# A two-input scan for the lead prefix sums, delta made on GpSimd, and a new interleaving of the lead steps

### What does this kernel compute?

```python
x_dbl = einsum('bld,ed->ble', x, W_xproj)          # x: layer-normed, (4, 1024, 512)
delta = softplus(einsum('blr,dr->bld', x_dbl[..., :64], W_dt) + b_dt)
Bm, Cm = x_dbl[..., 64:80], x_dbl[..., 80:]
A = -exp(A_log)                                    # (512, 16)
# per position: h = exp(delta * A) * h + delta * Bm * x ;  y = einsum('bdn,bn->bd', h, Cm)
x = x0 + y + x * D_param
...
h = gelu(bitlinear(layernorm(x), w_fc))            # 512 -> 2048
x = x + bitlinear(h, w_proj)                       # 2048 -> 512
```

### Which lines change?

The prefix sum of a lead block no longer waits for delta: the scan's two inputs are max(z, 0) with its correction and the logarithm, both added to the running state. Delta itself is made by GpSimd, which writes it over `work_lead` ahead of its product `du`. The matmuls that made a bank of ones are gone, so that `plus_one(2)` has a bank of its own. The places of the GpSimd steps, of the diagonals and of the other work between the lead steps are set anew. TensorE's wait in `own_ut(2)` follows the bank's new user.

```diff
     BY_POOL = [(n, a) for n in DIRECT for a in range(ND)]
-    POOL_STEPS = [5, 8, 9, 11, 13, 15, 16, 18, 21, 24, 32, 37, 44, 50, 55, 62]
+    POOL_STEPS = [4, 8, 9, 10, 12, 13, 16, 20, 23, 28, 32, 37, 41, 50, 55, 62]
     lead_steps = []
...
     AT = dict(
-        pe_lead_dut=3, warm_delta=28, warm_dut1=10, warm_dut2=0, warm_dut3=10,
-        pe_ut0=3, pe_ut1=5, pe_ut2=6, pe_ut3=9, pe_dc0=7, pe_dc1=9, pe_dc2=13, pe_dc3=13, pe_bt=17, pe_z0=19, pe_z1=20,
-        pe_z2=23, pe_z3=26, pe_gamma=19, pe_dut0=54, pe_dut1=54, dve_r0=25, dve_z0=30, dve_r1=28, dve_z1=41,
-        dve_gamma=22, abs0=7, abs0b=16, abs1=0, abs2=8, skip_dg=31, act_lead_dut0=0, act_lead_dut1=0, act_lead_dut2=4,
-        act_lead_dut3=5, act_ut0=8, act_ut1=11, act_dc=16, act_bt=18, act_z0=23, act_e0=24, act_z1=28, act_e1=28,
-        act_ln=34, act_dut0=61, act_dut1=63, abs3=9, round0=24, round1=40, round2=42, round3=53, sign0=28, sign1=45,
-        sign2=52, sign3=60, corr0=38, corr1=41, du0=42, du1=51, ln0=34, ln1=48,
+        pe_lead_dut=1, warm_delta=31, warm_dut1=7, warm_dut2=1, warm_dut3=9, pe_ut0=3, pe_ut1=5, pe_ut2=7, pe_ut3=8,
+        pe_dc0=9, pe_dc1=9, pe_dc2=13, pe_dc3=13, pe_bt=17, pe_z0=18, pe_z1=20, pe_z2=23, pe_z3=23, pe_gamma=19,
+        pe_dut0=54, pe_dut1=56, dve_r0=22, dve_z0=31, dve_r1=26, dve_z1=46, dve_gamma=22, abs0=5, abs0b=10, abs1=3,
+        abs2=8, skip_dg=29, act_lead_dut0=3, act_lead_dut1=3, act_lead_dut2=7, act_lead_dut3=7, act_ut0=8, act_ut1=10,
+        act_dc=13, act_bt=17, act_z0=23, act_e0=24, act_z1=26, act_e1=26, act_ln=36, act_dut0=59, act_dut1=63, abs3=9,
+        round0=22, round1=43, round2=45, round3=52, sign0=26, sign1=48, sign2=53, sign3=59, corr0=33, corr1=33, du0=43,
+        du1=63, ln0=36, ln1=48,
     )
...
     SKIP_FROM, SKIP_FIRST = 12, 2
-    DIAG_AT = [None, None, 1, 1, 2, 14, 15, 36, 37, 41, 46, 56]
+    DIAG_AT = [None, None, 2, 5, 8, 9, 11, 16, 48, 49, 51, 63]
     with ExitStack() as ctx:
...
         da_direct = fill[LEAD_FILLS]
-        ones_row = y[:, 2]
-        plus_bank = [y[:, 3], y[:, 0], y[:, 3], y[:, 3]]
+        plus_bank = [y[:, 3], y[:, 0], y[:, 2], y[:, 3]]
         xl_in = [sem(f"xl_in{t}") for t in range(NT)]
...
         skip_dg_ready = sem("skip_dg_ready")
-        ones_full = sem("ones_full")
         skip_done = sem("skip_done")
...
                                             ALU.subtract).then_inc(corr_ready, 1)
-                def add_ln(c, g):
-                    pool.wait_ge(ln_ready, after(c, g))
-                    pool.wait_ge(z_ready, after(c, g))
-                    both = delta[:, c, channels(c, g)].rearrange("p a t -> p (a t)")
-                    nc.gpsimd.tensor_tensor(both, both, ln_out[c][:, span(c, g)], ALU.add).then_inc(delta_ready, 1)
+                def add_ln(g):
+                    pool.wait_ge(ln_ready, g + 1)
+                    pool.wait_ge(z_ready, g + 1)
+                    nc.gpsimd.tensor_tensor(work[LEAD][:, span(LEAD, g)], delta[:, LEAD, g], ln_out[LEAD][:, span(LEAD, g)],
+                                            ALU.add).then_inc(delta_ready, 1)
                 def du(c, g):
                     pool.wait_ge(delta_ready, after(c, g))
-                    nc.gpsimd.tensor_tensor(work[c][:, span(c, g)], delta[:, c, channels(c, g)].rearrange("p a t -> p (a t)"),
+                    factor = work[LEAD][:, span(LEAD, g)] if c == LEAD else delta[:, c, channels(c, g)].rearrange("p a t -> p (a t)")
+                    nc.gpsimd.tensor_tensor(work[c][:, span(c, g)], factor,
                                             ut[:, c, channels(c, g)].rearrange("p a t -> p (a t)"), ALU.mult).then_inc(du_ready, 1)
...
                     else:
+                        pool.wait_ge(dsum_ready, ND)
                         pool.wait_ge(delta_ready, ND)
...
                 pool.wait_ge(id_ready, 5)
-                diagonal(LEAD, 0, LEAD_DIAG[0])
-                du(LEAD, 0)
-                du(LEAD, 1)
-                diagonal(LEAD, 1, LEAD_DIAG[1])
-                for g in (2, 3):
+                for g in range(ND):
+                    if g < 2:
+                        diagonal(LEAD, g, LEAD_DIAG[g])
+                    add_ln(g)
                     du(LEAD, g)
...
                             correction(OWN, p)
-                        if "ln" not in OWN_BY_DVE and i == AT[f"ln{p}"]:
-                            add_ln(OWN, p)
                         if "du" not in OWN_BY_DVE and i == AT[f"du{p}"]:
...
                         act.wait_ge(ut_ready, NT)
-                    if g >= 2:
-                        act.wait_ge(corr_ready, g - 1 if g == 2 else g)
+                    if g == 3:
+                        act.wait_ge(corr_ready, 1)
                     nc.scalar.activation(plus_bank[g], work[LEAD][:, g * CH:(g + 1) * CH], ACT.Identity, bias=1.0).then_inc(plus_ready, 1)
...
                     if a == 2:
-                        pe.wait_ge(dsum_ready, ND)
+                        pe.wait_ge(corr_ready, ND)
                     for t in range(NT):
...
                 make_z(LEAD, 3)
-                for t in range(NT):
-                    i = nc.tensor.matmul(ones_row[:, t * P:(t + 1) * P], ident[:, :], ones[:, :], start=True, stop=True)
-                i.then_inc(ones_full, 1)
                 pe.wait_ge(bt_ready, 1)
...
                 def delta_sums(a):
-                    dve.wait_ge(delta_ready, a + 1)
-                    dve.wait_ge(ones_full, 1)
-                    nc.vector.tensor_tensor_scan(dsum[:, a, 1:CH + 1], ones_row, delta[:, LEAD, a], 0.0,
-                                                 ALU.mult, ALU.add).then_inc(dsum_ready, 1)
+                    dve.wait_ge(z_ready, a + 1)
+                    dve.wait_ge(ln_ready, a + 1)
+                    nc.vector.tensor_tensor_scan(dsum[:, a, 1:CH + 1], delta[:, LEAD, a], ln_out[LEAD][:, a * CH:(a + 1) * CH], 0.0,
+                                                 ALU.add, ALU.add).then_inc(dsum_ready, 1)
                 def magnitudes(h):
...
                 excess(1)
-                add_ln(LEAD, 0)
                 delta_sums(0)
...
                 nc.vector.tensor_scalar(neg_a[:, :, :], neg_a[:, :, :], -1.0, None, ALU.mult).then_inc(a_ready, 1)
-                add_ln(LEAD, 1)
                 excess(2)
...
                 positive(LEAD, 2)
-                add_ln(LEAD, 2)
                 excess(3)
+                delta_sums(2)
                 positive(LEAD, 3)
-                add_ln(LEAD, 3)
-                delta_sums(2)
                 delta_sums(3)
```

### What did one profiled run look like?

The page is one execution under the profiler, slowest core; times in us unless marked ns, Lnnn a source line. Parts: engine busy times, 40 slices in busy tenths (PEclk is TensorE's granted clock), DMA queues, the critical chain, the costliest instruction groups (busy, mean ns, idle before and its releaser), DMA issues.

```text
span 243.5 us, 4552 instructions; the slowest of 8 cores (242.2 to 243.5 us)
## 1 busy us (share of the span) xinstructions
PE 222.7 (91%) x1610; PEld 180.5 (74%) x1610; DVE 206.9 (85%) x352; ACT 194.1 (80%) x333; POOL 146.9 (60%) x133
## 2 busy tenths in 40 slices
PE   5879889899887998899999998978899999999995
PEld 5847787678886998899988997966764445555574
DVE  2468997799999999999999999999965899899431
ACT  2338999999996699999999999995559778965420
POOL 3022689995583595999999999997576000031010
PEclk9999999999999999999999999999999999999999
DMA  6998900001206438950000000000000000001111
GB/s 125 258 324 253 288 23 4 1 5 61 114 1 207 140 109 249 285 223 0 3 3 0 3 0 0 3 0 0 3 1 4 0 0 0 3 0 43 43 45 45
DMA packets 4672, 17.47 MB, mean 72 GB/s; under 512 B 1237, under 2 KB 1493, under 8 KB 2986
## 3 DMA queue, kind: packets, MB, share of 16 engines
q1 hardware_dynamic: 4650, 17.18, 23.0%
HBM read 16.09 MB, written 1.09 MB: 71 GB/s over the span
## 4 chain that ended last, share of the span: by engine, by line
PE 49%; POOL 5%; DVE 5%; issue 1%; DVEq 0%; POOLq 0%
PE y L1108 11%; PE aux L1156 10%; PE y L1012 9%; PE aux L981 4%; PE dbu L981 4%; POOL pp L572 3%; PE aux L989 3%; DVE hh L1372 3%; PE y L1139 2%; POOL ut L572 2%; PE dbu L989 2%; PE dbu L1156 1%; PE dbu L329 1%; DVE ut L1372 1%; PE y L999 1%
## 5 line engine op out<-in xcount | busy, mean ns | idle before, releaser
L572 POOL TENSOR_TENSOR pp<-hh,cb 128x1024 f32<-128x1024 f32 (+2 forms) x24 | 50.7, 2128 | 5.9 <-DVE hh L1372 3.8
L690 ACT ACTIVATE w<-delta,neg_a 128x512 f32<-128x512 f32 x64 | 43.2, 707 | 0.4 <-DVE hh L1372 0.4
L981 PE MATMUL dbu<-bs,dut 128*128 128x128 f32 x256 | 32.4, 277 | 2.6 <-DVE w L1348 2.1
L981 PEld LDWEIGHTS dbu<-bs,dut 128*128 128x128 f32 x256 | 30.5, 192 | 4.9 <-issue 3.3
L690 ACT ACTIVATE w<-dsum,neg_a 128x512 f32<-128x512 f32 x48 | 31.4, 710 | 0.0
L710 ACT ACTIVATE bs<-dut,bt 128x512 f32<-128x512 f32 x44 | 30.9, 708 | 0.0
L1108 PE MATMUL y<-w,delta 128*128 128x512 f16 x128 | 28.9, 379 | 0.8 <-DVE delta L1431 0.8
L1012 PE MATMUL y<-ident,pp 128*128 128x128 f32 x172 | 26.7, 277 | 2.6 <-POOL pp L572 2.5
L1372 DVE TENSOR_TENSOR_SCAN hh<-w,hst,aux 128x512 f32<-128x512 f32 (+1 forms) x26 | 28.5, 1135 | 0.0
L1156 PE MATMUL aux<-w,cb 128*128 128x512 f16 (+1 forms) x128 | 26.8, 352 | 0.0
L1372 DVE TENSOR_TENSOR_SCAN hh<-w,hst,dbu 128x512 f32<-128x512 f32 (+1 forms) x22 | 24.7, 1163 | 0.3
(11 more groups left out here) (189 smaller groups left out, 504.6 us busy)
## 6 DMA issues: line engine op xcount, KB each, us to landing
cb<-in_w_pieces SPq DMA_DIRECT2D x4, 1024.0 KB, 10.6
cb<-c_dram SPq DMA_DIRECT2D x4, 1024.0 KB, 5.9
xl<-in_x_lead SPq DMA_DIRECT2D x4, 256.0 KB, 4.3
xo<-in_x_own SPq DMA_DIRECT2D x2, 512.0 KB, 9.7
hh<-b_dram SPq DMA_DIRECT2D x1, 1024.0 KB, 8.7
work_lead<-in_w_pieces SPq DMA_DIRECT2D x1, 1024.0 KB, 6.9
dsum<-in_w_pieces SPq DMA_DIRECT2D x1, 1024.0 KB, 10.8
xl<-in_w_pieces SPq DMA_DIRECT2D x1, 1024.0 KB, 13.8
```

The costliest lines, as they stand in the source:

```text
L572: nc.gpsimd.tensor_tensor(out, state, rows, ALU.mult).then_inc(prod_pool, 1)
L690: nc.scalar.activation(da[:, g % DA], source, ACT.Exp, scale=neg_a[:, a, n:n + 1]).then_inc(exp_ready, 1)
L981: i = nc.tensor.matmul(fill[bank_of(f)][:, t * P:(t + 1) * P], dut[:, c, t, a * P:(a + 1) * P], lead_dg[:, j, t] if c == LEAD else dg[j][: ...
```

### How long did it take before?

| what | value |
|---|---|
| time, median of 3 runs | 245.31 us (245.16 to 245.37) |
| the profiled execution's own time | 245.27 us |
| its span on the slowest core (all eight) | 243.5 us (242.2 to 243.5) |
| granted TensorE clock, all slices | full speed |
| busy, whole span: TensorE, VectorE, ScalarE, GpSimd | 222.7, 206.9, 194.1, 146.9 us |
| busy, 50 to 100 us: VectorE, ScalarE, GpSimd | 49.3, 45.4, 33.6 us |
| VectorE's waits from 33 to 97 us: for ScalarE's decay in PSUM, for TensorE's fills | 2.3, 1.3 us |

### Did it help?

New time over old: 1.0242, so slower.

| what | before | after |
|---|---|---|
| time, median of 4 runs | 245.24 us (245.02 to 245.37) | 251.13 us (251.09 to 251.21) |
| ratio, 95% interval | | 1.0242 (1.0224 to 1.0259) |
| span of the profiled execution, slowest core | 243.5 us | 249.4 us |
| step 0 and step 16 of the lead half start on VectorE | 33.84, 49.81 us | 34.99, 53.94 us |
| first scan of the own half starts | 95.19 us | 101.11 us |

All of the loss lies ahead of the own half: its first scan starts 5.92 us later, and the time is 5.89 us longer. At step 16 already 4.13 us are lost; 1.8 us more go between step 16 and the end of the lead half.

What follows compares the result with a forecast made beforehand. VectorE was taken to bound the lead half; most of the 2.5 us freed there would become waits for GpSimd and ScalarE, leaving 0.3 to 0.6 us gained: 244.8 us, range 243.5 to 246.0.

Steps and rivals of the forecast that it cites:

- VectorE sets the pace of the lead half, and a delay there moves the end by as much: Lead half, 33.84 to about 94.5 us: VectorE runs 64 steps, own-half scans follow, so ending earlier moves the end about equally.
- The scan stays near 1.2 us, so the last prefix sum ends near 31.3 us: Lead scans before the first step: four 0.69 us additions leave VectorE, so the last prefix sum ends 31.3, not 33.8 us.
- GpSimd runs eight operations of 1.28 us, until 34.4 us: GpSimd from 23.16 us: with the additions, eight operations and a 1.05 us diagonal; its fourth product ended at 33.04 before.
- TensorE's transposes of the third and fourth product stand before the second fill, so VectorE waits after step 0: Start of the lead steps: VectorE will wait after step 0 for the second fill, behind the third and fourth du transposes.
- From there GpSimd needs six diagonals and seven products to step 16, 15.1 us, and step 16 can start no earlier: GpSimd up to step 16: diagonals 6.3 us and products 8.8 us, done by 49.5 us; step 16 started at 49.81 before.
- ScalarE gives no more: ScalarE before the second weight magnitudes: same decays, evacuations and magnitudes, no idle time, magnitudes at 36.90 us; no gain there.
- Behind step 16 VectorE has the same work as before: Lead half once steps run densely: VectorE's work is unchanged from there, keeping the 0.3 to 0.6 us left.
- The way to the other side: Slower case, chance 0.22: late fill after step 0 and decays at GpSimd steps 8, 9, 10 hold VectorE a microsecond; 246.2 us.

### Why was the prediction wrong?

The forecast was 244.8 us, a little faster; the kernel takes 251.13 us, 5.9 us slower than before. **The main cause is that the new scan reads both of its inputs from SBUF while GpSimd adds and multiplies out of SBUF: the two engines keep each other waiting.** The scan that it replaced read its ones from PSUM. With the scan's second input taken from PSUM (z in place of the logarithm) and TensorE and ScalarE made to wait for that scan, the kernel takes 247.89 us, 3.2 us less; with the ones of the old scan read from SBUF, and nothing else changed, the kernel before goes from 245.3 to 248.0 us.

- *VectorE sets the pace of the lead half, and a delay there moves the end by as much.* Right: its first scan of the own half starts 5.92 us later, and the time grew by 5.89.
- *The scan stays near 1.2 us, so the last prefix sum ends near 31.3 us.* Wrong. The four scans took 2.34, 1.52, 1.21 and 1.52 us, and the last ended at 33.08. The 1.2 us were those of a scan with one input in PSUM; the diff moves that input, which is to be seen in the operand list, `ones_row` (PSUM) against `ln_out` (SBUF).
- *GpSimd runs eight operations of 1.28 us, until 34.4 us.* This is the step that failed most. Four of the eight took 2.07 to 2.23 us, because a scan was running when they began, and the last ended at 38.09 us. With the scan's second input in PSUM all eight took 1.26 to 1.30 us, and the last ended at 34.55: the sum was right for operations that meet nothing. The Trainium skill, page "SBUF — State Buffer", section "Who interferes with whom", says that a VectorE instruction with two SBUF inputs contends with a GpSimd instruction that reads SBUF, since its second input comes through a read interface that the two share, and calls this sharing an exclusive lock. The trace agrees: 1.28 becomes 2.1 to 2.2 us on GpSimd, and 1.21 becomes 2.34 on VectorE, whichever began later, and the later one ends 1.06 to 1.09 us behind the end of the other. In the kernel before, a scan of 1.22 us with its ones in PSUM ran beside a product of 1.27 us, and neither was longer for it.
- *TensorE's transposes of the third and fourth product stand before the second fill, so VectorE waits after step 0.* Right: it waited 4.12 us. But this order is not the main cause: with the transposes put back behind the third fill, where they stood before, the kernel took 250.20 us, 0.9 us less.
- *From there GpSimd needs six diagonals and seven products to step 16, 15.1 us, and step 16 can start no earlier.* The count was right: 38.09 to about 52.8 us, 14.7. But these products were not what VectorE waited for: from step 4 to step 16 each was ready 1.2 to 2.2 us before its step started, and VectorE's two long waits in that stretch (0.97 and 0.76 us) were for ScalarE's decays. Step 16 came at 53.94 us and not near 49.5 because the fill behind the transposes of the fourth product came late.
- *ScalarE gives no more.* Right in itself, but no loss was drawn from it. With the additions on GpSimd, nothing in their way (the scans' second input in PSUM) and the old interleaving, the kernel took 246.80 us, 1.4 more than before: the second product ends 1.2 us later, ScalarE idles 1.74 us for its transposes, and VectorE's first step then waits 1.60 us for ScalarE's decay. The prediction's sum looked only at the fourth product. That this chain makes up the 1.4 us is read from the trace; no run changed it alone.
- *Behind step 16 VectorE has the same work as before.* Wrong by 1.8 us: from step 16 to the own half it took 47.17 us in place of 45.38. The work is the same, but it stands elsewhere. The new interleaving alone, in the kernel before, gave a time of 246.78 us; its step 16 came 0.3 us earlier, and 1.8 us went behind it, about 1.2 in two waits for TensorE's fills (0.57 and 0.67 us) and about 0.7 in weight roundings and clips together (9.93 us in the changed kernel, 9.23 before): two of the four roundings took 2.1 to 2.2 us, where GpSimd's operations met them.
- *The way to the other side was a late fill and decays in a row, worth a microsecond.* The side was right. The late fill came, and the order that makes it was worth 0.9 us; the decays in a row show no longer wait, as VectorE waited 1.7 us for decays in all where it had waited 2.3. The 3.3 us that the two engines cost each other were not foreseen.

The sum that the runs support, each measured against the kernel before timed with it: 1.4 us for the additions on GpSimd, 1.2 for the interleaving, 3.3 for the scan's second SBUF input, together 5.9.

### What carries over to other kernels?

Before moving work between VectorE and GpSimd, list for each VectorE operation that will overlap GpSimd where its inputs lie: a second input in SBUF can make either engine wait out the other's operation (up to 1.1 us here, on operations of 1.2 to 1.3). Scans and weighted sums that read one input from PSUM kept their 1.21 to 1.22 and 0.66 to 0.69 us beside GpSimd's operations. A bank of constants in PSUM that looks like waste can be what keeps the two apart. And a move that fits the average load of an engine must be checked at every consumer of what it delays, here ScalarE at the second product and not only at the fourth.

### What did the runs show of the hardware?

- A broadcast operand in SBUF acts as an input of its own: one column of an SBUF tile, read for all 512 elements of the scan, made two scans take 3.36 us in place of 2.33 and the product beside them 2.11 in place of 1.28, against ones in a PSUM bank.
- VectorE's `TENSOR_SCALAR` on a 128x2048 tile in SBUF, with one tensor input, met GpSimd as well: up to 2.18 us in place of 1.28, and a product of GpSimd beside one of them 2.27 in place of 1.28. The same section of the Trainium skill's page "SBUF — State Buffer" lists `tensor_scalar` among the operations that can take the shared ports.
- TensorE's granted clock fell to its lower level, 1.2 GHz (0.50 of 2.4), in the changed kernel while it waited for GpSimd: it had been idle 3.98 us, and the four transposes behind that took 1.11 us in place of 0.65, the eight fill matmuls 1.91 in place of 1.06. By stretch (time, busy us and count of TensorE, its weight loads, VectorE, ScalarE, GpSimd, then the granted clock as a share of 2.4 GHz, and DMA):

```profile
25.00:30.00 5.00, 2.01 (x17) 1.56 (x15) 5.00 (x8) 4.97 (x10) 4.92 (x4) 0.90 0.96 277
30.00:35.00 5.00, 2.94 (x13) 2.63 (x13) 3.06 (x4) 2.03 (x3) 4.92 (x3) 0.50 0.09 39
35.00:40.00 5.00, 3.67 (x31) 3.35 (x31) 0.88 (x3) 4.79 (x10) 4.92 (x5) 0.92 0.00 2
```

It made step 0 later, by the 1.3 us of these two groups at most. Step 1 waited for the fourth product, which ended at 38.09 us, with the clock back by then (0.65 and 1.06 us), so the 4.12 us wait is not the clock's. With the scans' second input in PSUM the same two groups were as slow (1.11 and 1.92 us), so the clock is no part of the 3.3 us that this gave back.
